# A four-layer graph network: batch-norm work deferred, half groups at two ends, written-out orders

### What does this kernel compute?

```python
def _L0_gnn_ref(features, A, W1, b1, g1, be1, W2, b2, g2, be2):
    ...
    A_hat = A_norm * dinv[:, None] * dinv[None, :]
    agg = jnp.einsum('nm,bmd->bnd', A_hat, features)
    x = agg.reshape(-1, d)
    h = jax.nn.relu(_batchnorm(x @ W1.T + b1, g1, be1))     # 128 -> 256, statistics over all tokens
    out = _batchnorm(h @ W2.T + b2, g2, be2)                # 256 -> 128
    ...

def _L1_gnn_ref(x, adj, Wg0, bg0, Wg1, bg1, Wih, Whh, bih, bhh):
    ...
    h = jax.nn.relu(jnp.einsum('ts,bsh->bth', adj, x @ Wg0 + bg0))
    h = jax.nn.relu(jnp.einsum('ts,bsh->bth', adj, h @ Wg1 + bg1))
    for p in range(1, MAX_SKIP + 1):                        # LSTM over windows of p tokens
        nw = Tv // p
        wins = h[:, :nw * p, :].reshape(Bv * nw, p, Hd)
        last = _lstm_last(Wih[p - 1], Whh[p - 1], bih[p - 1], bhh[p - 1], wins)
        idx = jnp.arange(nw) * p + (p - 1)
        h = h.at[:, idx, :].set(last.reshape(Bv, nw, Hd))
    return h
...
h = jnp.maximum(_layernorm(x, axis=-1), 0.0)
x = x + _L0_gnn_ref(h, adj, ...)
h = jnp.maximum(_layernorm(x, axis=-1), 0.0)
x = x + _L1_gnn_ref(h, adj, ...)
h = jnp.maximum(_layernorm(x, axis=-1), 0.0)
x = x + _L2_gnn_ref(h, adj, ...)        # two graph convolutions
h = jnp.maximum(_layernorm(x, axis=-1), 0.0)
x = x + _L3_gnn_ref(h, adj, ...)        # one attention head over the graph
```

### What does the change do?

1. The graph, its transpose and the identity come in one transfer of 128 x 384 (`graph`), already with zeros, ahead of the others on ScalarE's queue. The degrees are computed after group 0 instead of after group 1, ScalarE normalises all four tiles of groups 0 and 1 (`ALL_BY_ACT`), and the first spin has five narrower matmuls (256 columns) in place of three wide ones.
2. The two halves of W1's product have semaphores of their own. The second half of groups 12 to 15 (`FIRST_LATE`) is computed after the first half of all groups, and each half has a batch norm of its own. The first half of the second product of groups 0 to 4 (`AHEAD_OUT`) runs ahead of the second halves, over six PSUM banks. The spin of the first batch norm is gone.
3. The tables that VectorE made after that batch norm (mask, split bias rows, scaled weights, gate biases) are made by GpSimd.
4. Layer 1 runs over 17 groups, the first two of two tiles; the pieces of its opening stand in lists of their own for each engine. The LSTM's first step waits for the first half of the batches, and its first three steps then for the banks and data that they take.
5. Layers 2 and 3, and the stores, run over 17 groups, the last two of two tiles; their closing pieces stand in lists of their own for each engine.

```diff
-SPIN_FIRST, SPIN_BN1, SPIN_BN2, SPIN_L1 = 3, 6, 5, 4
+SPIN_FIRST, SPIN_BN2, SPIN_L1 = 5, 5, 4
+FIRST_LATE = 12
+OUT_BANKS = (6, 7, 0, 1, 2, 3)
+AHEAD_OUT = 5
+ALL_BY_ACT = 2
...
+L1_TILES = [GT // 2] * 2 + [GT] * (NG - 1)
...
+L1_OPENING_PE = pieces_of("""
+back.0 back.1 back.2 back.3 agg.0 back.4 w0.0 agg.1 back.5 w1.0 w0.1 agg.2 back.6 agg2.0 w1.1 agg.3 w0.2
+agg2.1 agg.4 w0.3 w1.2 back.7 w0.4 agg.5
+""")
...
+LATE_TILES = [GT] * (NG - 1) + [GT // 2] * 2
...
+def in_order(stages, opening):
+    depth = max(lag for lag, _ in stages)
+    return opening + [(name, t - lag) for t in range(L1_NG + depth) for lag, name in stages
+                      if 0 <= t - lag < L1_NG and (name, t - lag) not in opening]
...
+CLOSING_PE = pieces_of("""
+l2_turn.11 back.12 neigh2.10 turn_probs.7 neigh1.11 conv2.10 l3_turn.9 attend.7 scores.8 values.9 conv1.11
...
+values.16 turn_probs.14 scores.16 attend.14 turn_probs.15 attend.15 turn_probs.16 attend.16
+""")
...
-def in_turns(stages, done):
+def in_turns(stages, done, closing):
     depth = max(lag for lag, _ in stages)
-    return [(name, t - lag) for t in range(NG + depth) for lag, name in stages
-            if 0 <= t - lag < NG and (name, t - lag) not in done]
+    return [(name, t - lag) for t in range(LATE_NG + depth) for lag, name in stages
+            if 0 <= t - lag < LATE_NG and (name, t - lag) not in done and (name, t - lag) not in closing] + closing
...
         @block.scalar
         def _(act):
-            act.dma_start(mats[:, M_EYE, :], mats_d[:, M_EYE, :]).then_inc(eye_in, 16)
-            act.wait_ge(zeroed, 2)
-            for b in range(2):
-                q = slice(b * T, (b + 1) * T)
-                act.dma_start(A[q, q], adj_d).then_inc(adj_in, 16)
-                act.dma_start(AT[q, q], adjt_d).then_inc(adj_in, 16)
+            act.dma_start(graph[:], graph_d).then_inc(graph_in, 16)
...
+            for g in range(FIRST_LATE, NG):
+                second_half(g, g % 2)
+            for g in range(AHEAD_OUT):
+                act_a(g, g % 2)
+            for g in range(NG):
+                if g >= AHEAD_OUT:
+                    act_a(g, g % 2)
+                act_b(g, g % 2)
             act.wait_ge(s("bn2_ready"), 1)
...
         @block.vector
...
+            moments_of(0, "a")
+            hidden_stats(FIRST_LATE, 1)
+            hidden_stats(FIRST_LATE + 1, 1)
+            close_batch_norm(0, "a")
+            for g in range(FIRST_LATE + 2, NG):
+                hidden_stats(g, 1)
+            moments_of(1, "b")
+            close_batch_norm(1, "b")
...
         @block.tensor
...
+            each_group([(0, l0_aggregate), (1, first_half), (1, early_second_half)])
+            for g in range(FIRST_LATE, NG):
+                second_half(g, g % 2)
...
+            out_a, out_b = l0_out(0, "a"), l0_out(1, "b")
             pe.wait_ge(mats_in, 16)
+            for g in range(AHEAD_OUT):
+                out_a(g, g % 2)
...
+            for g in range(NG):
+                if g >= AHEAD_OUT:
+                    out_a(g, g % 2)
+                out_b(g, g % 2)
...
-            spin(0, SPIN_BN1, weights)
...
-            pe.wait_ge(s("l1_lo"), NG)
+            pe.wait_ge(s("l1_lo"), L1_HALF)
+            pe.wait_ge(s("tables"), 1)
...
+                if n < 2:
+                    pe.wait_ge(s("l0c_x"), L1_NG)
+                    pe.wait_ge(s("l1_v"), L1_NG)
+                elif n == 2:
+                    pe.wait_ge(s("l1_lo"), L1_NG)
                 for gate, name in order:
+                    if n < 2 and gate == GATE_G:
+                        pe.wait_ge(s("l1_u"), last_in_bank(n))
+                    elif n < 2 and gate == GATE_O:
+                        pe.wait_ge(s("l1_lo"), last_in_bank(n))
...
-            for name, g in in_turns(LATE_PE, pieces(EARLY_PE)):
+            for name, g in in_turns(LATE_PE, pieces(EARLY_PE), CLOSING_PE):
                 stages[name](g, g % 2)
```

More of the change, by code:

```diff
@@ L78, in input_from, with pieces_of @@
     return least
+L1_TILES = [GT // 2] * 2 + [GT] * (NG - 1)
+L1_FIRST = [sum(L1_TILES[:g]) for g in range(len(L1_TILES))]
+L1_NG = len(L1_TILES)
+L1_HALF = L1_FIRST.index(TILES // 2)
+def pieces_of(names):
+    return [(name, int(g)) for name, g in (piece.split(".") for piece in names.split())]
+L1_PE = ((5, "w1"), (0, "back"), (3, "w0"), (6, "agg2"), (2, "agg"))
+L1_ACT = ((0, "affine"), (3, "aggregate"), (2, "norm"), (4, "relu1"), (6, "relu2"))
+L1_DVE = ((0, "residual"), (3, "add_bg0"), (0, "stats"), (6, "low"), (4, "add_bg1"))
+L1_OPENING_PE = pieces_of("""
+back.0 back.1 back.2 back.3 agg.0 back.4 w0.0 agg.1 back.5 w1.0 w0.1 agg.2 back.6 agg2.0 w1.1 agg.3 w0.2
+agg2.1 agg.4 w0.3 w1.2 back.7 w0.4 agg.5
+""")
+L1_OPENING_ACT = pieces_of("""
+affine.0 affine.1 affine.2 affine.3 affine.4 norm.0 norm.1 affine.5 aggregate.0 norm.2 relu1.0 aggregate.1
+affine.6 norm.3 relu1.1 aggregate.2 norm.4 aggregate.3 affine.7 relu1.2 aggregate.4 relu2.0 norm.5 relu2.1
+relu1.3
+""")
+L1_OPENING_DVE = pieces_of("""
+residual.0 residual.1 stats.0 stats.1 residual.2 residual.3 stats.2 stats.3 add_bg0.0 residual.4 residual.5
+stats.4 add_bg0.1 add_bg1.0 add_bg1.1 stats.5 add_bg0.2 residual.6 add_bg0.3 stats.6 residual.7 low.0
+add_bg0.4 add_bg1.2 stats.7 add_bg1.3 low.1
+""")
+LATE_TILES = [GT] * (NG - 1) + [GT // 2] * 2
+LATE_FIRST = [sum(LATE_TILES[:g]) for g in range(len(LATE_TILES))]
+LATE_NG = len(LATE_TILES)
 LATE_PE = ((0, "back"), (1, "l2_turn"), (2, "neigh2"), (4, "scores"), (1, "neigh1"), (5, "turn_probs"),
@@ L146, in past, with each_group, build @@
     eng.wait_ge(semaphore, value)
-def each_group(stages, turns=2):
+def each_group(stages, turns=2, groups=NG):
     depth = max(lag for lag, _ in stages)
-    for t in range(NG + depth):
+    for t in range(groups + depth):
         for lag, stage in stages:
-            if 0 <= t - lag < NG:
+            if 0 <= t - lag < groups:
                 stage(t - lag, (t - lag) % turns)
-def build(nc, x_d, adj_d, adjt_d, mats_d, lstm_d, vecs_d, rows_d, out_d):
+def build(nc, x_d, graph_d, mats_d, lstm_d, vecs_d, rows_d, out_d):
     ctx = ExitStack()
@@ L171, in build @@
         rows = sb("rows", [P, N_ROWS, P])
-        A = sb("A", [P, P])
-        AT = sb("AT", [P, P])
+        graph = sb("graph", [P, 3, P])
+        A, AT, eye = (graph[:, k, :] for k in (G_A, G_AT, G_EYE))
         AhatT = sb("AhatT", [P, P])
@@ L269, in _ @@
                     sp.dma_start(group(X, turn * XQ + q), group(x_d, turn * XQ + q)).then_inc(x_in[q], 16)
-            sp.wait_ge(s("l0c_z"), NG // 2)
+            sp.wait_ge(s("l0c_z"), L1_HALF)
             sp.dma_start(raw_w[:], lstm_d).then_inc(lstm_in, 16)
-            with sp.Fori(0, NG) as g:
+            for g in range(LATE_NG):
                 sp.wait_ge(s("l3_x"), g + 1)
-                sp.dma_start(group(out_d, g), group(X, g)).then_inc(x_out, 16)
-            sp.wait_ge(x_out, 16 * NG)
+                sp.dma_start(late_group(out_d, g), late_group(X, g)).then_inc(x_out, 16)
+            sp.wait_ge(x_out, 16 * LATE_NG)
         def windows(h, p, j, half, u):
@@ L304, in bank, with hidden_data, out_bank @@
             return PS[:, 2 * gate + bank_set(n), 0:width(p)]
+        def hidden_data(g, par):
+            return st[:, 2, par, :] if g < FIRST_LATE else group(Y2, g)
+        def out_bank(g):
+            return OUT_BANKS[g % len(OUT_BANKS)]
         def two(stage):
@@ L316, in staging, with normalise @@
             return {"l0": st_0[:, 1], "l1": st_0[:, 1], "l2": early[:, L2_H], "l3": late[:, L3_H]}[ph]
-        def normalise(act, ph, g, par, used, count=GT):
+        def normalise(act, ph, g, par, used, some=GT):
             act.wait_ge(s(ph + "_norm"), g + 1)
             past(act, used, g - 1)
-            for i in range(count):
-                last = nc.scalar.activation(tile(staging(ph)[:, par, :], i), X[:, bass.ds((g * GT + i) * P, P)],
+            first, count = tiles_of(ph, g)
+            for i in range(min(count, some)):
+                last = nc.scalar.activation(tile(staging(ph)[:, par, :], i), X[:, bass.ds((first + i) * P, P)],
                                             ACT.Relu, bias=norm[:, of(ph), par, 1, i:i + 1], scale=norm[:, of(ph), par, 0, i:i + 1])
@@ L338, in token_stats @@
             past(dve, s(ph + "_norm"), g - 1)
-            for i in range(GT):
+            first, count = tiles_of(ph, g)
+            for i in range(count):
                 nc.vector.bn_stats(tstats[:, of(ph), par, i, :],
-                                   X[:, bass.ds((g * GT + i) * P, P)]).then_inc(s(ph + "_st"), 1)
-            for i in range(GT):
-                dve.wait_ge(s(ph + "_st"), g * GT + (i + 1))
+                                   X[:, bass.ds((first + i) * P, P)]).then_inc(s(ph + "_st"), 1)
+            for i in range(count):
+                dve.wait_ge(s(ph + "_st"), first + (i + 1))
                 last = nc.vector.bn_aggr(moments[:, of(ph), par, i, :], tstats[:, of(ph), par, i, :])
@@ L356, in stage @@
```

(114 more changed lines are left out.)

361 lines of the change are left out of this document (194 added, 167 removed).

### What does the profiler show before the change?

The page is one execution under the profiler, slowest core; times in us unless marked ns, Lnnn a source line. Parts: engine busy times, 40 slices in busy tenths (PEclk is TensorE's granted clock), DMA queues, the critical chain, the costliest instruction groups (busy, mean ns, idle before and its releaser), DMA issues.

```text
span 584.1 us, 9601 instructions
## 1 busy us (share of the span) xinstructions
PE 555.1 (95%) x2924; PEld 431.7 (74%) x2924; DVE 476.4 (82%) x1341; ACT 438.7 (75%) x906; POOL 152.8 (26%) x242
## 2 busy tenths in 40 slices
PE   6999999999989999999999999999989999999974
PEld 3554444788877888888888889777668787878753
DVE  6998787899758999988878778887578989898773
ACT  3998783999868798879676675665568878787762
POOL 3441002323640000000000002321275656564310
PEclk9999999999999999999999999999999999999997
DMA  8300000030000000000000000000000010101001
GB/s 254 112 2 1 0 1 1 2 145 1 2 0 1 1 0 2 0 1 1 2 0 1 1 1 0 1 2 1 1 0 20 20 37 20 37 19 38 20 37 54
DMA packets 5841, 12.22 MB, mean 21 GB/s; under 512 B 1056, under 2 KB 1440, under 8 KB 5664
## 3 DMA queue, kind: packets, MB, share of 16 engines
q1 hardware_dynamic: 4752, 10.49, 5.0%
q10 hardware_dynamic: 1040, 1.14, 0.8%
HBM read 7.43 MB, written 4.19 MB: 20 GB/s over the span
## 4 chain that ended last, share of the span: by engine, by line
PE 54%; DVE 6%; ACT 4%; issue 2%; POOL 1%; DVEq 0%; ACTq 0%
PE PS L1045 19%; PE PS L1054 11%; PE PS L842 7%; PE PS L849 4%; PE PS L996 3%; PE PS L1020 2%; PE PS L979 2%; PE PS L962 2%; PE PS L964 2%; PE PS L1006 1%; ACT gates L555 1%; ACT early L323 1%; DVE cell L805 1%; DVE ig L803 1%; DVE gates L821 1%
## 5 line engine op out<-in xcount | busy, mean ns | idle before, releaser
L555 ACT ACTIVATE gates<-PS,gate_bias 128x512 f32<-128x512 f32 (+1 forms) x230 | 145.0, 672 | 32.0 <-PE PS L1054 22.5
L1045 PE MATMUL PS<-h_hi,w 128*128 128x512 f32 (+1 forms) x460 | 145.7, 385 | 3.4 <-DVE h_lo L724 1.4
L1045 PEld LDWEIGHTS PS<-h_hi,w 128*128 128x128 f32 x460 | 86.4, 188 | 21.2 <-issue 3.1
L1045 PE MATMUL PS<-h_lo,w 128*128 128x512 f32 (+1 forms) x230 | 88.1, 383 | 0.0
L1054 PE MATMUL PS<-s_hi,w 128*128 128x512 f32 (+1 forms) x256 | 82.1, 381 | 1.1 <-DVE s_lo L825 1.0
L421 POOL TENSOR_TENSOR early<-h_hi,h_lo 128x512 f32<-128x512 f32 x16 | 21.3, 1339 | 193.6 <-DVE h_lo L825 193.6
L340 DVE BATCH_NORM_STATS2 tstats<-X 128x6 f32<-128x128 f32 x256 | 55.7, 280 | 5.1 <-DMA X<-in_x 3.8
L821 DVE TENSOR_TENSOR gates<-gates 128x512 f32<-128x512 f32 (+1 forms) x66 | 44.3, 671 | 16.0 <-ACT gates L569 15.6
L1054 PEld LDWEIGHTS PS<-s_hi,w 128*128 128x128 f32 x256 | 48.1, 188 | 9.6 <-DVE s_lo L825 2.0
L569 ACT ACTIVATE gates<-cell 128x512 f32<-128x512 f32 (+1 forms) x50 | 30.6, 611 | 31.8 <-DVE cell L808 31.6
L323 ACT ACTIVATE st<-X,norm 128x128 f32<-128x128 f32 x112 | 47.3, 508 | 6.8 <-POOL norm L383 6.8
(11 more groups left out here) (133 smaller groups left out, 1176.7 us busy)
## 6 DMA issues: line engine op xcount, KB each, us to landing
X<-in_x SPq DMA_DIRECT2D x16, 256.0 KB, 3.8
out<-X SPq DMA_DIRECT2D x16, 256.0 KB, 2.0
raw_w<-in_lstm SPq DMA_DIRECT2D x1, 2048.0 KB, 8.2
mats<-in_mats ACTq DMA_DIRECT2D x1, 640.0 KB, 8.0
rows<-in_rows ACTq DMA_DIRECT2D x1, 192.0 KB, 6.7
mats<-in_mats ACTq DMA_DIRECT2D x1, 128.0 KB, 4.2
mats<-in_mats ACTq DMA_DIRECT2D x1, 64.0 KB, 3.2
A<-in_adj ACTq DMA_DIRECT2D x2, 16.0 KB, 3.6
```

The source lines that it names most:

```text
L555: nc.scalar.activation(gates[:, n % 2, gate, 0:width(p)], bank(gate, n, p), func, bias=gate_bias[:, col:col + 1]).then_inc(s(name + "_done ...
L1045: last = mm(bank(gate, n, p), wt[:, p - 1, gate, :], windows((h_hi, h_lo)[part], p, j, half, u), start=k == 0, stop=k == 2 and j == 0)
```

### How long did it take before?

| what | before |
|---|---|
| median of 3 runs | 587.11 us (585.95 to 587.28) |
| the profiled execution, its own time | 586.22 us |
| its span in the trace | 584.1 us |
| TensorE busy | 555.1 us (95%) |
| VectorE / ScalarE / GpSimd busy | 476.4 / 438.7 / 152.8 us |
| mean granted TensorE clock | 0.993 of full speed |

### Faster or slower?

Change in run time: -1.6%.

The changed kernel took 577.95 us (median of 4, 575.80 to 578.28) against 587.14 us for the kernel before beside it: a ratio of 0.9841, with a 95% interval of 0.9819 to 0.9864. Measured once more, later, it took 576.19 us against 587.17 us, a ratio of 0.9810 (0.9774 to 0.9845). So it is faster by 9 to 11 us. The two medians differ with the executions: three with a mean granted clock of 0.997 to 0.999 took 575.64 to 575.80 us, three at 0.990 took 577.77 to 578.06 us, and two at 0.995 took 576.62 and 578.28 us.

The account below looks back on a forecast made before the run. TensorE was taken to bound the kernel, so time is won only where it idles or spins: 4.5 + 1.2 + 2 + 1.4 + 4 = 13.1 us, less about 1 us for additional groups, giving 575 us, between 570 and 582 us.

Parts of the forecast that it names:

- First batch norm: Seam between W1 and W2 matmuls: deferred and advanced halves fill 6.5 us, a bubble of about 1.7 us remains, 4.5 us won.
- Start: First aggregation, at 10.89 us, held by the graph's chain: one transfer and earlier degrees bring it forward by 1.2 us.
- Layer 1 and the hand-over: Layer 1's opening: half groups fill the pipeline sooner, about 2 us; hand-over to the LSTM: the 1.41 us wait goes.
- Drain: End of the kernel, where one group's chain through four engines drains alone: two half groups shorten each link, 4 us won.
- The microsecond that was set aside for the additional groups: Whole kernel: about 1 us subtracted from the gains for the additional groups' instructions.
- The strongest way to a slower kernel: Layers 2 and 3: a misplaced closing piece holds up other engines, losing more than seams give, about 591 us; slower: 0.05.

### Why was the prediction right in sum and wrong in parts?

The forecast was 575 us, 570 to 582; measured were 577.95 and 576.19 us. The changed kernel was profiled twice, and lengths between the same events in the traces are compared. The parts of the forecast, one by one:

- **First batch norm: forecast 4.5 us, measured 1.2 to 1.6 us. This is the step that failed.** The forecast compared TensorE's hole between the last W1 matmul and the first of W2 before (6.54 us) with the hole after (about 1.7 us) and took the stages on both sides for unchanged. The hole came out as forecast, 1.57 us. But the W2 stage grew by 2.01 us. With buffers of their own for the ten activations of the first five groups, and nothing else changed, it shrank from 29.48 to 27.98 us and the kernel took 574.68 us in place of 576.19: three quarters of that growth were ScalarE and TensorE handing two buffers per half back and forth; most of the rest is the 0.36 us of two small setup products that moved out of the hole into the stage. The Trainium skill, in Perfetto Trace Analysis under Optimization Strategy, says that a gap that repeats on an engine which should be saturated can mean too few buffers; the 1.5 us that own buffers gave back agree, though here the waits stand in ScalarE's rows (3.0 us in five) and TensorE's rows show no gap.
- The deferred halves of W1 weren't free either. From the third aggregation to the last W1 matmul it took 41.61 and 41.87 us in the two profiles, against 40.27 us before and 40.10 us with the old order at this batch norm put back into the changed kernel. So the new order lengthens that stage by 1.3 to 1.8 us. The stage is paced by ScalarE: between 40 and 50 us of the changed kernel it was busy for all 10.00 us and TensorE for 9.24 (9.89 before). Matmuls taken out of such a stage leave TensorE idle there and lengthen what follows. This reason is read from the traces; no run tried the deferral by itself.
- With the whole old order at the batch norm put back, the way from the third aggregation to the end of W2 took 74.11 us in place of 72.66 to 72.92, so deferring and advancing the halves is worth little over a microsecond. The hole that came back was 6.54 us again with the batch norm's tables still made by GpSimd, so moving them won nothing there. What ended that hole was the spin: W2's first data were ready some 2.4 us before its first matmul, and 1.7 us in the kernel before. The forecast counted the spin as part of the hole and not as its cause. What a shorter spin would have won was not tried.
- **Start: forecast 1.2 us, measured 1.0 us at the first aggregation and 1.18 us at the third** in the second profile (9.89 against 10.89 us, 14.24 against 15.42 us). In the first profile 0.77 us were won at the first and 0.56 us lost at the third, as the first aggregation ran at half pace and the second was slowed too. The forecast named the graph's chain as what held the start. By the row before, the wait that ended last was for VectorE's normalised tile (10.51 to 10.74 us), which VectorE made behind that chain; the change gives this tile to ScalarE, a part that the forecast did not name. No run put the start back by itself.
- **Layer 1 and the hand-over: forecast 2 and 1.4 us, measured 1.8 and 1.7 us** when layer 1 was put back to whole groups, its old order and the old wait of the LSTM (579.06 us). The LSTM's earlier start reached the end whole, because the LSTM's length did not change (259.5 and 259.7 us).
- **Drain: forecast 4 us, measured 3.1 us** between the kernel with whole late groups in order of lags (155.61 us from the LSTM's end) and the changed one (152.50). In order of lags, each stage works a fixed number of groups behind the first one. The forecast's reason, shorter links by half groups, is not enough: half groups in the old order took 157.46 us. It is the written-out order of the closing pieces together with the halves. What the order alone would win, and how much of either figure is the clock (at 0.50 for the last 14 us with halves in the old order, 4 us with whole groups, 1 us in the changed kernel), stays open.
- The microsecond that was set aside for the additional groups can't be seen by itself; it is within these lengths.

The main cause of the measured 9 to 11 us is thus at places where TensorE had idled or spun: layer 1 with its hand-over (3.5 us: 77.98 against 74.50 us from W2 to the LSTM), the drain (3.1 us), and, by little over a microsecond each, the batch-norm seam and the start. The lengths from the second profile of the changed kernel add up: 1.18 + 1.36 + 3.46 - 0.33 + 4.43 = 10.1 us of span, in the order start, batch norm, layer 1 with its hand-over, LSTM and drain. The last term holds 1.3 us by which the old drain was longer in the kernel before (156.93 us) than in the changed kernel with that drain put back (155.61). These arose in the last 8 us alone, where the clock was at 0.50 for 7 us in the one and 4 us in the other. That the sum of 12 us came so near was partly luck: the batch-norm term was 3 us too large and the drain 0.9 us, and these 1.3 us and the microsecond set aside made up for 2.3 us of it. The strongest way to a slower kernel, a closing list that stalls the pipeline of layers 2 and 3, did not come: with the lists in place that part was the shortest (152.50 us).

### What carries over to other kernels?

Before a hole is filled with deferred work, see which engine paces the stage that gives up the work: here ScalarE did, and of the 4.97 us by which TensorE's hole shrank, 1.3 us were lost in that stage. Count the buffers of work that is run ahead: runs of five pieces over two buffers cost 1.5 us here. See too whether the data or the spin ends a wait: here the spin outlasted the data by 1.7 us in the kernel before. And when a small change is judged by one profile, compare lengths between events and the clock in them, since the start and the end of one program moved by 1.7 and 1.1 us between two of its own executions.

### What did the runs show of the hardware?

The changed kernel's first eight aggregating matmuls took 2.08 us in one profile and 1.16 us in another, with the same instructions ahead of them; the granted clock read 1.00 in both. 2.08 us is also what the kernel before needed for its last eight attention matmuls, of the same shape, at a granted clock of 0.50, which is the level of 1.2 GHz, against 1.16 us for the eight of the group before them at 1.00. So TensorE seems to have been at its lower level there although the clock's row did not say so. The Trainium skill, in TensorE: Matmul & The Clock Gate, Part 1, says that the lower level is the default and activity lifts it, and that the moment varies from run to run; the two profiles agree as to the variation, by these durations and not by the clock's row.
